# Expert rows written to their places during attention, expert tiles loaded whole, sums formed in SBUF

### Which function is being tuned?

```python
# x: (16, 64, 256) = 1024 tokens of 256; ctx: (16, 64, 64); all float32
# H = 16 heads, E = 16 experts, F = 224, TOP_K = 4
x = x + xattn(layernorm(x), ctx)
#   q = x Wq.T ; q_big = q w_kc_q ; kv = rope(ctx)
#   scores = (q_big W_qr) . (kv W_kr) ; softmax ; ctx_c = attn kv
#   out = (ctx_c w_kc_kv) Wo.T
x = x + ffn(layernorm(x))
#   logits = x router_w.T + expert_bias ; scores = softmax(logits)
#   top_w, top_idx = top_k(scores, 4) ; top_w /= sum(top_w)
#   act = silu(x gate[e]) * (x up[e]) ; out_e = act down[e]
#   result = sum over the 4 chosen experts of top_w * out_e
```

### What does the change do?

During attention each tile's rows, now with the token number as a 273rd value, are written by four scatters of 128 rows (one for each choice of expert) from three rotating buffers straight to expert * CAP + rank in `rows`; `rows` is filled before with padding rows. The one-hot products and the table of slots are gone. SyncE loads each expert tile as 128 neighbouring rows; the last tile of an expert is read so that it ends at the expert's last row, and the rows that the tile ahead already held are sent past the bounds by MASK. ScalarE copies the token numbers of a tile out of the loaded rows late, after the activation's transpose. Logits come after two of eight projections (after none in the last steps) and in another PSUM bank, and the rank products stand ahead of the attention product. The loop's first 32 tiles have no branches. At the end `out` and `odd` are loaded to SBUF in four chunks, added by VectorE and stored.

```diff
+            sp.wait_ge(setup, 4)
+            sp.dma_start(rows[0:ROWS, :].rearrange("(e c) i -> c e i", c=CAP)[0:P, :, :],
+                         PADR[:, :].unsqueeze(1).to_broadcast([P, E, XR])).then_inc(padded, 16)
+            sp.dma_start(rows[ROWS:ROWS + P, :], PADR[:, :]).then_inc(padded, 16)
...
-            def store(t):
-                if not no_tile(t):
-
-                    sp.wait_ge(x1_done, t + 1)
-                    sp.dma_start(out[bass.ts(t, P), :], X[:, bass.ds(t, 1), :].rearrange("p a i -> p (a i)")).then_inc(x1_stored, 16)
-
-                    sp.wait_ge(l2_done, t + 1)
-                    sp.dma_start(rows[bass.ts(t, P), 0:D], XE[:, 0:D]).then_inc(row_stored, 16)
-                if not no_tile(t - 1):
-                    sp.wait_ge(wt_done, t)
-                    sp.dma_start(rows[bass.ts(t - 1, P), D:XR], XE[:, D:XR]).then_inc(weight_stored, 16)
-
-            store(0)
-            with sp.Fori(1, T) as t:
-                store(t)
-            store(T)
+            for t in range(T):
+                sp.wait_ge(x1_done, t + 1)
+                sp.dma_start(out[t * P:(t + 1) * P, :], X[:, t, :]).then_inc(x1_stored, 16)
+
+            for k in range(XB):
+                sp.wait_ge(sent[k], 16 * TOPK * len(range(k, T, XB)))
+            sp.wait_ge(tab_ready, 3)
+            used = tiles_used(mybir.EngineType.SP)
+
+            def load(q, j, row):
+
+                g = UN * q + j
+                k = j % UN
+                if positive(g - UN + 1):
+                    sp.wait_ge(xg_done, g - UN + 1)
+                    sp.wait_ge(wc_done, g - UN + 1)
+                    sp.wait_ge(idx_ready, g - UN + 1)
+                sp.dma_start(XG[:, k, :], rows[bass.ds(row, P), :]).then_inc(gathered[k], 16)
+
+            def steps(q, ks):
+                for k, row in zip(ks, first_rows(mybir.EngineType.SP, UN * q + ks[0] + 1, len(ks))):
+                    load(q, k + 1, row)
+
+            load(0, 0, first_rows(mybir.EngineType.SP, 0, 1)[0])
+            steps(0, range(UN))
+            with sp.Fori(1, SURE) as q:
+                steps(q, range(UN))
+            with sp.Fori(SURE, NG) as q:
+                for k in range(UN):
+                    with sp.If(used > UN * q + k):
+                        steps(q, (k,))
+
+            sp.wait_ge(acc_done[1], 1)
+            for c in range(CH):
+                sp.dma_start(SUMB[:, c, :], chunk(odd, c)).then_inc(part_in[1][c], 16)
+            for c in range(0, CH, 2):
+                sp.wait_ge(summed, c + 1)
+                sp.dma_start(chunk(out, c), SUMA[:, c, :]).then_inc(merged, 16)
+            sp.wait_ge(merged, 16 * CH)
...
-            for t in range(T):
+            def place(t):
+
+                if no_tile(t):
+                    return
+                if t == 0:
+                    gp.wait_ge(padded, 32)
+                gp.wait_ge(l2_done, t + 1)
+                gp.wait_ge(wt_done, t + 1)
+                gp.wait_ge(place_done, t + 1)
+                for k in range(TOPK):
+                    gp.indirect_dma_start(out=rows, out_offset=bass.IndirectOffsetOnAxis(ap=PLACE[:, t % XB, k:k + 1], axis=0),
+                                          in_=XE[:, t % XB, :], in_offset=None).then_inc(sent[t % XB], 16)
+
+            for t in range(T + 1):
                 rstd2(t)
-
-            gp.wait_ge(row_stored, 16 * T)
-            gp.wait_ge(weight_stored, 16 * T)
+                place(t - 1)
+
             gp.wait_ge(x1_stored, 16 * T)
             gp.wait_ge(zeroed, 16)
 
-            gp.wait_ge(tab_ready, 2)
+            gp.wait_ge(tab_ready, 3)
             used = tiles_used(mybir.EngineType.Pool)
-            gp.wait_ge(slots_ready, 1)
 
             def met(*waits):
 
@@ -310,54 +364,38 @@
                 for s, n in waits:
                     gp.wait_ge(s, n)
 
-            def gather(q, j, rows_of):
-                k = j % UN
+            def add(q, j):
                 g = UN * q + j
                 if outside(g):
                     return
 
-                met((xg_done, g - UN + 1), (wc_done, g - UN + 1), (idx_ready, g - AHEAD + 1))
-                gp.indirect_dma_start(out=XG[:, k, :], out_offset=None, in_=rows,
-                                      in_offset=bass.IndirectOffsetOnAxis(ap=rows_of, axis=0)).then_inc(gathered[k], 16)
-
-            def add(q, j, rows_of):
-                g = UN * q + j
-                if outside(g):
-                    return
-
-                met((scaled, g + 1), (added[j % 2], nth_add(q, j - 2)))
+                met((scaled, g + 1), (idx_ready, g + 1), (added[j % 2], nth_add(q, j - 2)))
                 gp.indirect_dma_start(out=out if j % 2 == 0 else odd,
-                                      out_offset=bass.IndirectOffsetOnAxis(ap=rows_of, axis=0),
+                                      out_offset=bass.IndirectOffsetOnAxis(ap=IDX[:, j % UN:j % UN + 1], axis=0),
                                       in_=YW[:, j % UN, :], in_offset=None, bounds_check=B * S - 1, oob_is_err=False,
                                       compute_op=ALU.add).then_inc(added[j % 2], 16)
 
...
                 for j in (k, k + 1):
-                    met((idx_ready, UN * q + j + 1))
-                    add(q, j - BEHIND, IDX[:, j % UN, 1:2])
-
-                met(*((added[j % 2], nth_add(q, j - BEHIND)) for j in (k, k + 1)))
-                gp.dma_start(out.rearrange("(p t) i -> p (t i)", p=P), odd.rearrange("(p t) i -> p (t i)", p=P),
-                             accum_op=ALU.add, max_dma_last_dim=8 * D * 4).then_inc(merged, 16)
+                    add(q, j - BEHIND)
+                for j in (k, k + 1):
+                    met((added[j % 2], nth_add(q, j - BEHIND)))
+                    gp.sem_inc(acc_done[j % 2], 1)
...
                 exp(i, 0)
+                exp(i, 1)
                 top(i - 2)
-                exp(i, 1)
...
-            def index(q, k):
-
-                g = UN * q + k
-                n = nth_add(q, k - UN - BEHIND)
+
+            def index(q, j):
+
+                g = UN * q + j
+                if outside(g):
+                    return
+                act.wait_ge(gathered[j % UN], nth_gather(q, j))
+                n = nth_add(q, j - UN)
                 if positive(n):
-                    act.wait_ge(added[k % 2], n)
-                act.activation(IDX[:, k % UN, :], SLOT[:, bass.ds(g + AHEAD, 1), :].rearrange("p a i -> p (a i)"),
-                               ACT.Copy).then_inc(idx_ready, 1)
+                    act.wait_ge(added[j % 2], n)
+                act.activation(IDX[:, j % UN:j % UN + 1], MASK[:, bass.ds(g, 1)], ACT.Identity,
+                               bias=XG[:, j % UN, D + E:XR]).then_inc(idx_ready, 1)
...
+            act.wait_ge(acc_done[0], 1)
+            for c in range(CH):
+                act.dma_start(SUMA[:, c, :], chunk(out, c)).then_inc(part_in[0][c], 16)
+            for c in range(1, CH, 2):
+                act.wait_ge(summed, c + 1)
+                act.dma_start(chunk(out, c), SUMA[:, c, :]).then_inc(merged, 16)
...
-                    dve.wait_ge(xt2_done, t)
-                    dve.wait_ge(row_stored, 16 * t)
-                xt = X[:, bass.ds(t, 1), :].rearrange("p a i -> p (a i)")
-                dve.tensor_scalar(XN2[:, :], xt, MV2[:, 0:1], RSTD2[:, :], ALU.subtract, ALU.mult).then_inc(l2_done, 1)
+                k = t % XB
+                if t >= XB:
+                    dve.wait_ge(xt2_done, t - XB + 1)
+                    dve.wait_ge(sent[k], 16 * TOPK * (t // XB))
+                    dve.tensor_scalar(XE[:, k, D + E:XR], XE[:, k, D + E:XR], float(XB * P), None, ALU.add).then_inc(tok_done, 1)
+                dve.tensor_scalar(XE[:, k, 0:D], X[:, t, :], MV2[:, 0:1], RSTD2[:, :], ALU.subtract, ALU.mult).then_inc(l2_done, 1)
...
                     return
-                r = 7 * t
                 if positive(t):
-                    dve.wait_ge(rk, r)
+                    dve.wait_ge(rk, 2 * t)
                 dve.wait_ge(rk_done, t + 1)
-                dve.tensor_tensor(RK[:, :], bank[5][:, 0:E], RUN[:, :], ALU.add).then_inc(rk, 1)
-                dve.wait_ge(rk, r + 1)
-                dve.tensor_tensor(RUN[:, :], bank[5][:, E:2 * E], RUN[:, :], ALU.add).then_inc(rk_read, 1)
-
...
-            def rank_rows(t, k):
-
-                if k == 0:
-                    dve.wait_ge(rk, 7 * t + 7)
-                    dve.wait_ge(inv_done, t + 1)
-                    dve.wait_ge(ej_done, t + 1)
-                dve.tensor_scalar(OHS[:, k, :], IOTAH[:, :], S4F[:, k:k + 1], None, ALU.is_equal).then_inc(ohs_done, 1)
-                dve.tensor_scalar(VEJ[:, k, :], IOTAH[:, :], EJ4[:, k:k + 1], TOK[:, :],
-                                  ALU.is_equal, ALU.mult).then_inc(ohs_done, 1)
-
-            def rank(t):
-                if no_tile(t):
-                    return
-                rank_split(t)
-                for k in range(TOPK):
-                    rank_rows(t, k)
```

(158 more changed lines are left out.)

112 lines of the change are left out of this document (36 added, 76 removed).

### What did one profiled run look like?

How to read it: one execution, slowest core, us unless ns; L and a number is a source line. 1 busy time by engine, 2 the same in 40 slices (tenths; PEclk the granted TensorE clock), 3 DMA queues, 4 the chain that set the end, 5 groups by cost and what they waited for, 6 DMA issues and landing times.

```text
span 304.0 us, 7421 instructions
## 1 busy us (share of the span) xinstructions
PE 247.0 (81%) x2051; PEld 175.3 (58%) x2052; DVE 132.3 (44%) x505; ACT 126.7 (42%) x513; POOL 116.1 (38%) x101
## 2 busy tenths in 40 slices
PE   8686989999999999672589799989899999998200
PEld 6575777878878887261346455555555555555100
DVE  0652425397787887748613233223223323323100
ACT  1543558768769668300034233233333333333000
POOL 1240000000000000000064687787777777887610
PEclk9999999999999999677589999999999999999855
DMA  7999999920010110100022533544443453455452
GB/s 270 384 415 451 455 347 248 300 69 19 19 39 2 39 36 3 36 7 29 2 75 46 97 64 60 90 79 65 73 78 63 77 89 63 72 92 71 63 91 60
DMA packets 15591, 35.23 MB, mean 116 GB/s; under 512 B 4256, under 2 KB 11424, under 8 KB 14944
## 3 DMA queue, kind: packets, MB, share of 16 engines
q0 software_dynamic: 7776, 11.10, 21.8%
q1 hardware_dynamic: 6928, 21.33, 19.6%
q10 hardware_dynamic: 864, 2.50, 2.2%
HBM read 27.51 MB, written 9.37 MB: 121 GB/s over the span
## 4 chain that ended last, share of the span: by engine, by line
PE 55%; DMA 21%; DVE 12%; issue 5%; ACT 1%; POOL 1%; SPq 1%; POOLq 0%; DVEq 0%
PE bank L1136 14%; DMA XN<-rows,IDX 13%; PE bank L957 9%; PE bank L1160 7%; PE bank L1014 5%; DMA STAGE<-wq 5%; PE bank L1002 3%; PE bank L1125 3%; PE bank L985 3%; PE bank L975 2%; DVE WORK L600 2%; PE bank L1149 2%; DVE WORK L839 1%; PE bank L901 1%; DMA out<-WORK,IDX 1%
## 5 line engine op out<-in xcount | busy, mean ns | idle before, releaser
L1136 PE MATMUL bank<-WGU,XN 128*128 x156 | 67.8, 557 | 0.0
L292 POOL TENSOR_TENSOR RSTD<-VE,MH 128x1 f32<-128x1 f32 x8 | 4.3, 542 | 112.8 <-DVE VE L619 112.8
L320 POOL DMA_INDIRECT XN<-rows,IDX x39 | 38.5, 988 | 13.5 <-issue 7.3
L1160 PE MATMUL bank<-STAGE,CA 112*128 x156 | 40.0, 379 | 0.0
L429 ACT ACTIVATE WORK<-bank,NM 128x64 f32<-128x64 f32 x128 | 38.0, 328 | 2.2 <-DVE NM L590 2.1
L1136 PEld LDWEIGHTS bank<-WGU,XN 128*128 128x128 f32 x156 | 26.4, 189 | 17.4 <-issue 14.6
L329 POOL DMA_INDIRECT out<-WORK,IDX x20 | 31.8, 1590 | 11.1 <-issue 5.3
L829 DVE TENSOR_TENSOR WORK<-WORK,bank 128x224 f32<-128x224 f32 x39 | 15.1, 387 | 45.6 <-ACT WORK L513 45.6
L1014 PE MATMUL bank<-N,WORK 128*128 128x256 f32 x128 | 33.7, 410 | 0.3 <-ACT WORK L365 0.3
L329 POOL DMA_INDIRECT odd<-WORK,IDX x19 | 30.1, 1586 | 8.5 <-issue 8.5
L957 PE MATMUL bank<-XNT,M 128*128 128x128 f32 x256 | 31.1, 275 | 2.6 <-issue 2.6
(11 more groups left out here) (134 smaller groups left out, 331.9 us busy)
## 6 DMA issues: line engine op xcount, KB each, us to landing
WGU<-wgu SPq DMA_DIRECT2D x1, 7168.0 KB, 33.8
STAGE<-wd SPq DMA_DIRECT2D x1, 3584.0 KB, 21.5
STAGE<-wq SPq DMA_DIRECT2D x4, 512.0 KB, 15.3
STAGE<-woT SPq DMA_DIRECT2D x2, 1024.0 KB, 20.4
WORK<-kcqT_a SPq DMA_DIRECT2D x2, 512.0 KB, 9.1
X<-x ACTq DMA_DIRECT2D x2, 512.0 KB, 8.8
odd<-ZERO SPq DMA_DIRECT2D x1, 1024.0 KB, 23.9
out<-X SPq DMA_DIRECT2D x8, 128.0 KB, 1.7
```

The source lines that it names most:

```text
L320: gp.indirect_dma_start(out=XG[:, k, :], out_offset=None, in_=rows, in_offset=bass.IndirectOffsetOnAxis(ap=rows_of, axis=0)).then_inc(gath ...
L1136: last = pe.matmul(bank[2 + j % 2][:, 0:2 * F], XGT[:, j % 2, c, :], WGU[:, bass.ds(e, 1), c, :].rearrange("p a f -> p (a f)"), start=(c = ...
L1160: last = pe.matmul(bank[6 + j % 2][:, 0:D], ACT_T[:, j % 2, c, :], WD[:, bass.ds(e, 1), c, :].rearrange("p a f -> p (a f)"), start=(c == 0 ...
```

### What were the times without the change?

| | before |
|---|---|
| median time | 310.15 us |
| profiled execution: its own time / span | 305.76 / 304.0 us |
| TensorE busy | 247.0 us (81%) |
| VectorE, ScalarE busy | 132.3 us (44%), 126.7 us (42%) |
| GpSimd busy | 116.1 us (38%), of which 99.4 us after 160 us |
| mean granted clock of TensorE, 0 to 100 us / 100 to 130 / 130 to 160 / 160 to 304 | 1.00 / 0.89 / 0.72 / 0.94 |
| first transpose of an expert tile starts | 154.93 us |
| last result of an expert tile scaled, about | 281.5 us |
| last DMA (out <- odd) issued | 291.66 us |

### What was expected?

GpSimd was taken to bound the expert stage before the change, TensorE after it. Savings of 14 + 4 + 1 + 3 + 2 = 24 us off 310 gave a forecast of 286.5 us, range 280 to 295.

### Faster or slower?

Faster: a run takes 7.1% less time than it did.

| | before | after |
|---|---|---|
| median time, same chip (4 runs each) | 309.19 us | 288.7 us |
| ratio of the times | | 0.929 (0.918 to 0.940) |
| profiled execution: its own time / span | 305.76 / 304.0 us | 288.26 / 286.1 us |

A forecast was written before the change was run, and what follows sets the result against it.

The forecast's parts named there:

- the expert stage and its end: Expert tiles and what follows the last one: 14 us saved over 39 tiles, then about 4 us of GpSimd's add backlog.
- what comes ahead of it: Attention before the first expert tile: 3 us saved in its steps and net 2 us in its tail.
- GpSimd set the pace of the expert stage and TensorE would follow at its own: Expert stage: GpSimd's gather and add take 3.19 us a tile; without gathers TensorE becomes the bound, at 2.81 us where unwaiting.
- the feared chain of slow adds: Expert stage, in the strongest way to a slower kernel: adds landing in 6.5 us hold each accumulator chain at 3.3 us a tile.
- the stage would save 14 us, 2.85 us a tile: Expert stage: 39 tiles at 2.85 us instead of 3.22 us save 14 us.
- 4 us of backlog: After the last expert tile: GpSimd no longer works off a backlog of adds, about 4 us less.
- the merge would save 1 us: Kernel end: 1 MB loads, sums and stores by chunks take nearly the merge's 12.3 us, 1 us less.
- attention would save 3 us and its tail 2 us net: Attention: 0.4 us a step, 3 us in all; its tail saves about 3 us, net 2 us after the last scatters.
- VectorE's one-hot work: Attention steps: some 3.5 us a step leaves VectorE, for whose normalisation the transposes waited.
- The last eight scatters: Tail of attention: they need GpSimd for 1.3 to 1.9 us each and must land before SyncE can load.

### Why was the prediction right, and where its terms were wrong?

The forecast was 286.5 us, range 280 to 295; measured were 288.7 us against 309.19. The total held because two errors of opposite sign cancelled: too much was expected of the expert stage and its end (18 us, of which 5.7 came) and too little of what comes ahead of it (5 us, where 10.8 came). That they nearly cancelled was luck.

**The main cause.** The larger part of the gain lies ahead of the expert tiles: the first of them began 10.8 us sooner, of 17.9 us between the two profiles. The new order of TensorE's work in attention gives the largest share. With the old order put back alone the kernel took 0.956 of the time before instead of 0.929: six steps took 3.0 us more, and the last one 2.9 us more, the latter together with a lower granted clock. Next is the wait for the router's weights that no longer stands ahead of the queries: put back alone, it made the span 2.6 us longer. Another 1.9 us went between the last residual and the first expert tile (17.9 instead of 19.8 us). They did not come back with TensorE's old order (17.9 us again), and no run isolates their cause. In the expert stage 5.7 us went, since GpSimd no longer issues gathers, and 1.4 us at the end. By itself the mechanism of the gathers is the strongest: with plain loads as the only change, the kernel before fell from 306.5 to 287.8 us and its expert stage from 128.95 to 111.8 us. But in the full change the stage takes 11.5 us more than that, through two new costs, a late copy and a low clock.

**That GpSimd set the pace of the expert stage and TensorE would follow at its own: right.** One gather of 0.99 us, one add of 1.59 us and two gaps of 0.30 us made 3.19 us a tile. With plain loads as the only change the transposes followed each other every 2.81 us, and GpSimd waited 1.3 us ahead of each add. The adds stayed quick in the full change, 3.8 to 3.9 us from issue to landing (medians of the stage), so the feared chain of slow adds did not come.

**That the stage would save 14 us, 2.85 us a tile: this term failed.** It saved 5.7 us (128.95 to 123.23). The 14 us were even taken from too short a stage: the last result was read as scaled at about 281.5 us, but the timeline before has

```profile
283.40 0.48 DVE L839 TENSOR_SCALAR WORK<-bank,WC 128x256 f32<-128x256 f32 x1 [0.40 <-PE bank L1160]
```

so the 39 tiles took 3.31 us each and not 3.22, and with plain loads alone the stage became 17.2 us shorter. The step missed was to ask when a load may be issued. SyncE may fill a buffer only after ScalarE has copied its token numbers, and ScalarE does so late, after the activation's transpose one step on. In the chain the copy ran at 191.62 us and the load from 192.14 us on, and TensorE's transposes could start only at 195.27 us; gaps were 3.01 us on average. With the copy moved to VectorE the gaps were 2.84 us and the stage took 115.8 us, 7.5 us less (where its code was unchanged, the stage differed by up to 1 us between profiles); the kernel took 283.9 us. Moving it only earlier on ScalarE made the stage 2 us longer (125.2 us), as ScalarE then waited 55.7 us in all for adds to land. By an estimate with the figures of the Trainium skill, DMA: Bandwidth & Descriptors, section "Anatomy of one DMA — SWDGE (gpsimd) path" (about 2.0 us fixed and the bytes at 436 GB/s, fitted there for DMAs from GpSimd), 136.5 KB take 2.3 us. By that estimate the trace agrees for these loads from SyncE: medians were 2.1 us in the plain-loads run and 2.5 us in the changed kernel.

**That the stage would start at the old speed: unsaid and wrong.** TensorE's granted clock was 0.50, its lower level of 1.2 GHz, from 145 to 151 us, at the first tiles; before the change it was at 1.00 there. It had fallen by 132 us, while TensorE had little to do, returned to 1.00 by 142 us behind the products of zeros and fell again after an idle 2.1 us ahead of the first tile. Nine warm-up products instead of five kept it at 1.00 and shortened the stage from 123.2 to 119.5 us. The Trainium skill, TensorE: Matmul & The Clock Gate, section "What's actually happening", says that the clock is throttled by default and that activity releases it. The trace agrees: the level rose behind the products of zeros and fell behind the idle stretch, and the same four products took 3.19 us at 0.50 and 1.67 us at 1.00. The two losses, 7.5 and 3.7 us, add up to 11.2 of the 11.5 us by which the stage is longer than with the loads alone; the two remedies were not run together, so that they add up is an inference.

**That 4 us of backlog would go at the end: wrong.** The 6 us between the last result and the last add came from the same misread 281.5 us. From the last scaled result (283.88 us before, 267.38 after) to the issue of the last add it took 3.5 us before and 3.6 us after. It is no backlog: the last add goes to the same accumulator as the one of two tiles before and has to wait until that one has landed, 3.7 us after its issue; these two were issued 4.6 us apart before (282.78 and 287.40 us) and 4.7 us apart after (266.23 and 270.96 us), and 4.6 us apart with plain loads as the only change. (The profile after names an add to the other accumulator as what released the last one, but the kernel lets an add wait only for one to its own.)

**That the merge would save 1 us: right in the sum, by two terms that were not seen.** From the issue of the last add to the end it took 16.6 us before and 15.1 us after; with plain loads alone, where the merge in DRAM had stayed, it took 16.1 us, so 1 to 1.5 us went. The merge itself, from the landing of the last add, fell from 12.95 to 9.8 us. But that add landed 5.37 us after its issue instead of 3.65 us. In all six kernels with the chunked sums it took 4.25 to 5.46 us, and 3.76 us with plain loads alone. SyncE's loads of `odd` run beside it from 271.70 us on; that they delay it is likely, but no run shows it.

**That attention would save 3 us and its tail 2 us net: the steps right in size, the rest too small.** The first expert transpose came 10.8 us earlier. From the first query product to the attention product of the last step 3.1 us went, as forecast; from there to the first expert transpose 5.2 us, not 2. The wait for the router's weights, 2.6 us of idle TensorE ahead of the queries, was not counted at all. The steps gave 0.5 us each (0.4 was said), but through TensorE's order alone; VectorE's one-hot work, named first in the forecast, had cost nothing in the old order, since without that work a step still took 11.82 us. Two readings behind this term were too high as well. VectorE's busy time fell by 2.0 us a step (8.9 to 6.9 us, with the old order kept) and not by 3.5 us. TensorE stood idle for 0.4 us a step and not over 1 us, as the transposes before show:

```profile
109.26 0.66 PE L985 MATMUL bank<-CN,WORK 128*128 128x128 f32 x4 [0.39 <-DVE WORK L600]
```

And the forecast left out the clock in the last step: granted were 0.50 from 124 to 132 us before and 0.94 after, which goes with 3.3 us less. How much of that the order gives for certain stays open: with the new order and no change ahead of the expert stage, one run had 0.50 from 120 to 128 us and lost the gain again (10.5 us from the last attention product to the last residual). In the profiles of the changed kernel and of three variants of it with the new order the last step took 10.6 us from residual to residual, in that one run 14.4 us, and in the three kernels with the old order 13.3 to 14.2 us. The last eight scatters cost what was said of them at the lower bound, 1.3 us each, and the last landed 2.6 us after its issue.

### What carries over to other kernels?

When a queue is moved off an engine that sets the pace, ask at once what frees the buffer that the new queue fills: the last reader of it, and where that reader stands in its own engine's order. A small copy by an engine that reads the buffer anyway can release it a step sooner. And judge each wait at the head of a stage for whether what follows needs it yet; one for 24 KB of weights held 2.6 us.

### What did the runs show that was not expected?

- The order of an engine's work can decide whether a neighbour's work is seen: 2.0 us of busy time a step taken off VectorE moved nothing while TensorE kept its old order, whereas moving rank products of 0.2 us behind the transposes and logits two projections forward, together, gave 0.5 us a step.
- TensorE's clock joins stages: an idle stretch of 2.1 us ahead of the expert tiles went with six microseconds at half clock, and four more products of zeros, after which the clock stayed at 1.00, gave 3.7 us back in the stage. They may have held the first tile back by some 0.7 us (18.7 against 17.9 us from the last residual to it), but one profile with the five products had 18.6 us too.
- With plain loads and nothing late behind them, 39 tiles ran at 2.81 us with hardly a deviation, so the clean gap between two tiles in a trace that is held by another engine is a fair measure of what the stage can reach.
